# Row statistics through PSUM, transposes in two banks, two of sixteen scalings on another engine: one change to a 30-step FFN chain

**Profiler page.** One profiled execution on the slowest core, in us unless ns is written; L12 is line 12 of the kernel. 1 busy time (PEld: TensorE's weight loads), 2 busy tenths in 40 slices (PEclk: granted clock), 3 DMA queues, 4 the chain that ended last, 5 costly groups with the idle time before them and its releaser, 6 DMA issues.

```text
span 1864.2 us, 39526 instructions
## 1 busy us (share of the span) xinstructions
PE 1577.8 (85%) x10393; PEld 1269.4 (68%) x10393; DVE 1541.3 (83%) x5562; ACT 1210.6 (65%) x2556; POOL 1318.3 (71%) x1164
## 2 busy tenths in 40 slices
PE   3664199999999999999999999676549979999998
PEld 2553177777777777777777777565447768989986
DVE  5998999999999999999999999599993523444539
ACT  3775387777777778777777777277613335556652
POOL 3775377777877778877778777467647777755564
PEclk9998599999999999999999999899957999999999
DMA  9200000000000000000000000000021222222264
GB/s 267 84 0 1 1 1 0 0 0 0 0 0 0 0 0 0 0 0 0 0 0 0 0 0 0 0 2 0 8 89 52 67 76 83 87 75 71 69 189 127
DMA packets 81988, 62.84 MB, mean 34 GB/s; under 512 B 12752, under 2 KB 71120, under 8 KB 81936
## 3 DMA queue, kind: packets, MB, share of 16 engines
q1 hardware_dynamic: 72848, 43.48, 8.4%
q0 software_dynamic: 9088, 18.76, 3.0%
HBM read 28.89 MB, written 33.32 MB: 33 GB/s over the span
## 4 chain that ended last, share of the span: by engine, by line
DVE 39%; issue 27%; POOL 16%; PE 14%; ACT 2%; SPq 1%; DMA 1%; DVEq 1%; POOLq 0%; ACTq 0%
DVE cst L523 19%; POOL rows_in L1019 6%; DVE TH L515 6%; PE ps L1180 4%; PE ps L1169 4%; DVE vd L537 4%; POOL rows_out L1262 3%; POOL rstd L321 2%; POOL spare L338 2%; DVE X L1307 2%; PE ps L662 1%; DVE ps L507 1%; DVE vdd L546 1%; POOL nr L331 1%; POOL spare L330 1%
## 5 line engine op out<-in xcount | busy, mean ns | idle before, releaser
L662 PE MATMUL ps<-WT,GTr 128*128 128x128 f32 x3840 | 559.0, 289 | 0.0
L662 PEld LDWEIGHTS ps<-WT,GTr 128*128 128x128 f32 x3840 | 467.3, 192 | 109.6 <-issue 109.6
L639 POOL TENSOR_TENSOR vr<-vvar,half 128x16 f32<-128x16 f32 x120 | 348.0, 2900 | 190.7 <-DVE vvar L556 190.7
L644 POOL TENSOR_TENSOR wide<-wide,vr 128x512 f32<-128x512 f32 x360 | 418.9, 1191 | 9.4
L596 ACT ACTIVATE wide<-TH 128x512 f32<-128x512 f32 x480 | 307.3, 640 | 169.4 <-PE ps L675 86.9
L523 DVE BATCH_NORM_STATS2 cst<-wide 128x6 f32<-128x128 f32 x1920 | 411.9, 274 | 2.0 <-ACT wide L596 2.0
L675 PE MATMUL ps<-ident,wide 128*128 128x128 f32 x1920 | 297.3, 278 | 95.3 <-POOL wide L644 91.6
L601 ACT COPY GTr<-ps 128x512 f32<-128x512 f32 x480 | 281.5, 587 | 77.5 <-PE ps L675 77.4
L515 DVE TENSOR_TENSOR TH<-ps,TH 128x512 f32<-128x512 f32 x480 | 322.5, 672 | 0.0
L675 PEld LDWEIGHTS ps<-ident,wide 128*128 128x128 f32 x1920 | 221.9, 142 | 117.9 <-issue 53.2
L590 ACT ACTIVATE TH<-ps 128x512 f32<-128x512 f32 x480 | 285.7, 595 | 10.5 <-DVE ps L507 10.5
(11 more groups left out here) (186 smaller groups left out, 2338.2 us busy)
## 6 DMA issues: line engine op xcount, KB each, us to landing
small<-rows_in SPq DMA_DIRECT2D x78, 130.0 KB, 2.2
rows_in<-empty SPq DMA_DIRECT2D x2, 4940.0 KB, 20.1
X<-in_x SPq DMA_DIRECT2D x8, 512.0 KB, 7.4
wide<-rows_out SPq DMA_DIRECT2D x16, 256.0 KB, 5.3
spare<-rows_out SPq DMA_DIRECT2D x16, 256.0 KB, 4.8
out<-X SPq DMA_DIRECT2D x16, 256.0 KB, 2.3
rows_out<-cap,ydst POOLq DMA_INDIRECT x156, 2.3
spare<-in_L_ffn_W1p SPq DMA_DIRECT2D x8, 256.0 KB, 5.5
```

The source lines that it names most:

```text
L639: nc.gpsimd.tensor_tensor(vr[:, k, :], vvar[:, k, :], half[:, 0:16], ALU.pow).then_inc(fs["pow"], 1)
L644: nc.gpsimd.tensor_tensor(gg, gg, vr[:, k, lo:hi].unsqueeze(2).broadcast_to([P, hi - lo, C]), ALU.mult).then_inc(fs["scaled_p"], 1)
L662: last = nc.tensor.matmul(ps[:, j, i * C:(i + 1) * C], GTr[:, 4 * r + j, i * P:(i + 1) * P], WT[:], start=False, stop=(i == 3), skip_group ...
```

**Starting point.**

- time, median of 3 runs: 1868.84 us (1868.73 to 1870.01)
- span of the profiled execution, first to last instruction: 1864.2 us
- VectorE busy in the span: 1541.3 us (83%)
- TensorE busy: 1577.8 us (85%)
- ScalarE busy: 1210.6 us (65%)
- GpSimd busy: 1318.3 us (71%)
- granted TensorE clock, mean over the span: 0.953

**Task.**

```python
def _L0_ffn_ref(x, ln_w, ln_b, W, b):
    def step(h, _):
        h = h + 0.01 * jnp.tanh(h)
        h = h * jax.nn.sigmoid(h)
        h = _layernorm(h, ln_w, ln_b)      # (h - mu) * rsqrt(var + 1e-5) * w + bias
        h = jnp.einsum('bsc,dc->bsd', h, W) + b
        return (h, None)
    x, _ = jax.lax.scan(step, x, None, length=30)
    return x
x = x + _L0_gnn_ref(_layernorm(x, axis=-1), adj, L0_gnn_W, L0_gnn_a)
x = x + _L0_ffn_ref(_layernorm(x, axis=-1), L0_ffn_ln_w, L0_ffn_ln_b, L0_ffn_W, L0_ffn_b)
x = x + _L1_gnn_ref(_layernorm(x, axis=-1), adj, L1_gnn_W, L1_gnn_a)
x = x + _L1_ffn_ref(...)                   # shared and routed experts
```

**Modification.** Of VectorE's scaling of tiles 14 and 15 nothing is left; ScalarE does it with two activations. The sums of the two half-row means and of the two half-row second moments go into PSUM bank 6, as does a second copy of the mean's deviation, so that each VectorE statistics step reads at most one operand from SBUF. The variance is kept as C times its value, and the weights carry the factor of sqrt(C). The transposes use banks 4 and 5 by turns, and each waits for the copy two groups earlier.

```diff
+        STATS = 6
+        vsum = ps[:, STATS, 0:64].rearrange("p (k t u) -> p k t u", k=2, u=2)
         vd = sb("vd", [P, 2, 16])
-        vs2 = sb("vs2", [P, 2, 16])
+        vd_ps = ps[:, STATS, 64:96].rearrange("p (k t) -> p k t", k=2)
         vdd = sb("vdd", [P, 2, 16])
-        vv = sb("vv", [P, 2, 16])
...
                 if lag1:
                     v.wait_ge(fs["bn"], M * 16 + 16)
-                    nc.vector.tensor_tensor(vd[:, k, :], f6[:, :, 1], f6[:, :, 4], ALU.subtract).then_inc(fs["var"], 1)
-                    nc.vector.tensor_tensor(vs2[:, k, :], f6[:, :, 2], f6[:, :, 5], ALU.add).then_inc(fs["var"], 1)
-                if lag2:
-                    v.wait_ge(fs["pow"], L - 1)
-                    gg = GG[:, (r - 2) % 4].rearrange("p j (t c) -> p (j t) c", t=4)[:, POOL_SCALES:16, :]
-                    nc.vector.tensor_tensor(gg, gg, vr[:, r % 2, POOL_SCALES:16].unsqueeze(2).broadcast_to([P, 16 - POOL_SCALES, C]),
-                                            ALU.mult).then_inc(fs["scaled_v"], 1)
-                if lag1:
-                    v.wait_ge(fs["var"], M * 5 + 1)
-                    nc.vector.tensor_tensor(vdd[:, k, :], vd[:, k, :], vd[:, k, :], ALU.mult).then_inc(fs["var"], 1)
-                    v.wait_ge(fs["var"], M * 5 + 2)
-                    nc.vector.tensor_scalar(vv[:, k, :], vs2[:, k, :], 1.0 / C, EPS, ALU.mult,
-                                            ALU.add).then_inc(fs["var"], 1)
+                    pairs = f6.rearrange("p t (o u) -> p t u o", o=2)[:, :, 1:3, :]
+                    nc.vector.tensor_reduce(vsum[:, k], pairs, AX.X, ALU.add).then_inc(fs["var"], 1)
                 if hps:
                     bn(L, 1 - k, r, 0)
                 if lag1:
-                    v.wait_ge(fs["var"], M * 5 + 4)
+                    v.wait_ge(fs["var"], M * 4 + 1)
+                    nc.vector.scalar_tensor_tensor(out=vd[:, k, :], in0=vsum[:, k, :, 0], scalar=-0.5, in1=f6[:, :, 1],
+                                                   op0=ALU.mult, op1=ALU.add)
+                    nc.vector.scalar_tensor_tensor(out=vd_ps[:, k, :], in0=vsum[:, k, :, 0], scalar=-0.5, in1=f6[:, :, 1],
+                                                   op0=ALU.mult, op1=ALU.add).then_inc(fs["var"], 1)
+                    v.wait_ge(fs["var"], M * 4 + 2)
+                    nc.vector.scalar_tensor_tensor(out=vdd[:, k, :], in0=vd[:, k, :], scalar=float(C), in1=vd_ps[:, k, :],
+                                                   op0=ALU.mult, op1=ALU.mult).then_inc(fs["var"], 1)
+                    v.wait_ge(fs["var"], M * 4 + 3)
...
-                    nc.vector.scalar_tensor_tensor(out=vvar[:, k, :], in0=vdd[:, k, :], scalar=0.25, in1=vv[:, k, :],
-                                                   op0=ALU.mult, op1=ALU.add).then_inc(fs["var"], 1)
+                    nc.vector.scalar_tensor_tensor(out=vvar[:, k, :], in0=vsum[:, k, :, 1], scalar=C * EPS,
+                                                   in1=vdd[:, k, :], op0=ALU.add, op1=ALU.add).then_inc(fs["var"], 1)
...
-                nc.scalar.copy(GTr[:, 4 * r + j, :], ps[:, 4 + j, :]).then_inc(fs["gt"], 1)
+                nc.scalar.copy(GTr[:, 4 * r + j, :], ps[:, 4 + j % 2, :]).then_inc(fs["gt"], 1)
+
+            def scale(M, r):
+                a_.wait_ge(fs["pow"], M + 1)
+                for t in range(POOL_SCALES, 16):
+                    gg = GG[:, r, t // 4, (t % 4) * C:(t % 4 + 1) * C]
+                    last = nc.scalar.activation(gg, gg, ACT.Copy, scale=vr[:, r % 2, t:t + 1])
+                last.then_inc(fs["scaled_a"], 1)
...
+                    if lag2 and j == 1:
+                        scale(L - 2, (r - 2) % SETS)
                     if lag2:
                         copy(L - 2, (r - 2) % SETS, j)
...
-                p.wait_ge(fs["var"], M * 5 + 5)
+                p.wait_ge(fs["var"], M * 4 + 4)
...
-                    t_.wait_ge(fs["scaled_v"], M + 1)
-                if not (isinstance(M, int) and M < 1):
-                    t_.wait_ge(fs["gt"], (M - 1) * 4 + (j + 1))
+                    t_.wait_ge(fs["scaled_a"], M + 1)
+                if not (isinstance(M, int) and M < 1 and j < 2):
+                    t_.wait_ge(fs["gt"], M * 4 + (j - 1))
                 for i in range(4):
-                    last = nc.tensor.transpose(ps[:, 4 + j, i * P:(i + 1) * P], GG[:, r, j, i * C:(i + 1) * C], ident[:])
+                    last = nc.tensor.transpose(ps[:, 4 + j % 2, i * P:(i + 1) * P], GG[:, r, j, i * C:(i + 1) * C], ident[:])
...
-            link(nc.vector.tensor_scalar(fWc[:], fWw[:], fmean[:], HS, ALU.subtract, ALU.mult))
+            link(nc.vector.tensor_scalar(fWc[:], fWw[:], fmean[:], HS * C ** 0.5, ALU.subtract, ALU.mult))
```

More of the change, by code:

```diff
@@ L180, in build_program @@
         fs = {k: sem(f"f_{k}") for k in
-              "st1 st2 ve rs rh z0 z tanh hp silu bn var pow scaled_p scaled_v tr gt out".split()}
+              "st1 st2 ve rs rh z0 z tanh hp silu bn var pow scaled_p scaled_a tr gt out".split()}
         es = {k: sem(f"e_{k}") for k in
@@ L509, in first, with slot @@
                 last.then_inc(fs["z0"], 1)
-            def slot(L, r, hps=True, lag1=True, lag2=True, firsts=False):
+            def slot(L, r, hps=True, lag1=True, firsts=False):
                 def hp(j):
@@ L568, in chain_vector @@
                     chain_stats(v, L + 2)
-                slot(L, L, lag1=L >= 1, lag2=L >= 2, firsts=L < SETS - 1)
+                slot(L, L, lag1=L >= 1, firsts=L < SETS - 1)
             with v.Fori(1, ITERS) as it:
@@ L573, in chain_vector @@
             slot(NS, 0, hps=False)
-            slot(NS + 1, 1, hps=False, lag1=False)
             for gidx in range(G):
@@ L623, in chain_scalar @@
             for r in (2, 3):
+                scale(NS - SETS + r, r)
                 for j in range(4):
@@ L634, in slot @@
                 k = r % 2
-                p.wait_ge(fs["var"], M * 5 + 5)
+                p.wait_ge(fs["var"], M * 4 + 4)
                 if not (isinstance(M, int) and M < 2):
-                    p.wait_ge(fs["scaled_v"], M - 1)
+                    p.wait_ge(fs["scaled_a"], M - 1)
                     p.wait_ge(fs["scaled_p"], M * 3 - 3)
```

**Outcome.** Run time went down by 4.3%.

The changed kernel took 1788.87 us (median of four runs, 1787.80 to 1790.59), beside 1869.42 us for the kernel before, now also over four runs: a ratio of 0.9572, 95% interval 0.9559 to 0.9586, or 80.6 us less. The span of the profiled execution fell from 1864.2 to 1785.6 us.

A forecast was written before the change was run, and what follows sets the result against it. TensorE was to replace VectorE as the limit: 7.96 - 7.36 = 0.60 us a slot, less about 0.05 for remaining waits, times 120 slots is 66 us off 1868.8, giving 1803 us, range 1784 to 1836.

The forecast's parts named there:

- VectorE sets the pace, by waiting for GpSimd: Chain, old kernel: VectorE busy all 300.00 us, partly standing still while two-operand SBUF steps wait for GpSimd; slot 7.96 us.
- The whole wait, 1.70 us: VectorE's scaling of two tiles in each slot: 1.70 us during GpSimd's scalings, 0.41 begun later; 1.70 us counted as gone.
- VectorE's need: VectorE per slot after the change: 1.70 us gone, at most 0.4 us added by five small statistics steps, about 6.7 us.
- its wait for VectorE: GpSimd per slot: needs 2.90 + 3.52 us, 6.5 with hand-overs, and was to lose its wait for VectorE.
- At most one SBUF operand a step: VectorE's statistics steps: each gets at most one SBUF operand, since two-operand steps seem to wait for GpSimd's instruction in progress.
- TensorE becomes the limit at 1.84 us a group, 7.36 us a slot: Chain after the change: 1.84 us from one bias matmul to the next, four making a 7.36 us slot, 0.60 us less.
- 0.05 us a slot for remaining waits: Chain slot: about 0.05 us taken off the 0.60 us gain for waits expected to remain.
- The rival, ScalarE's two scalings holding back the copies: In-order scalings wait for the power, delay copies and two-bank transposes: slot 8.2 us, about 1898 us; chance of slower 0.07.
- the 0.4 us assumed: ScalarE per slot: two added scalings put at 0.4 us together, on top of 6.2 us, making 6.6.

**Why the prediction was right.**

The prediction said 1803 us, between 1784 and 1836, and faster; the kernel took 1788.87 us, 80.6 us less than before.

The main cause: before, VectorE set a slot of 8.00 us (one step of the chain for a quarter of the rows), because in each slot it stood still for GpSimd for 1.8 us; the change took that waiting away, and TensorE's own 7.36 us became the slot (150 groups of four tiles in 300 us before, 163 after). Over 120 slots this is 74.4 us, measured from the first power to the last.

- *VectorE sets the pace, by waiting for GpSimd.* Right. A VectorE step with two operands in SBUF, begun while a GpSimd scaling runs, waits. In the kernel before three such steps of a slot took 0.61 us (the statistics' subtraction), 1.11 (their addition) and 0.82 (the scaling) in the mean, against 0.17, 0.17 and 0.41 unhindered: 1.8 us of waiting, without which the 8.00 us of VectorE would be 6.2, under TensorE's 7.36. In the changed kernel, with the scaling of two tiles put back on VectorE and both operands in SBUF, that instruction took 816 ns in the mean, with the small one in PSUM 420 ns. The Trainium skill, on the page "SBUF — State Buffer", section "Who interferes with whom", says that a VectorE instruction with two SBUF inputs contends with a GpSimd instruction that reads SBUF, and one with at most one such input, outside the two-port modes, does not. These two runs agree.

- *The whole wait, 1.70 us, was booked on the scaling.* This was too simple, and harmless only because the change dealt with the statistics too. The 1.70 us were one slot's; in the mean the scaling took 0.82 us, and the addition waited longer. With the scaling moved to ScalarE and nothing else changed, the kernel took 1827.14 us, only 45 us less: the wait passed on to the squaring (1.43 us) or the addition (1.51 us) of the statistics. About 1.75 of the 1.8 us of waiting a slot were still there, and what was gained is about the scaling's own work. VectorE's need was put at 6.7 us a slot and is 6.4 (261.93 us of 300, at 7.36 us a slot); both are under TensorE's, so the forecast did not hang on it. Nor did GpSimd lose its wait for VectorE, as forecast (59.1 us of 300 before, 37.9 after); under TensorE's slot that cost nothing. With the new statistics and two transpose banks, but the scaling left on VectorE, it took 1796.73 us, 76 us less. So most of the gain comes with the statistics. The two banks were not tried alone, but with the scaling alone moved it was VectorE that stayed busy for all of 300 us, and VectorE does not use them. The two do not add up, since TensorE's 7.36 us ends both.

- *At most one SBUF operand a step is what frees VectorE.* This holds for the single instruction and not for the gain. With the sums and the deviation back in SBUF the changed kernel took 1790.18 us, as good as with PSUM. The change also replaced the early subtraction and addition by one reduction and moved the other steps behind a group's bn_stats, close to the variance that GpSimd waits for; at that time GpSimd has ended its scalings, and two-operand steps take 0.17 to 0.18 us. To run them at that time was enough. With all these steps in front of the group's bn_stats, the variance with them, the kernel took 1789.68 us, and they again began where the scalings ended. Whether PSUM operands would have been enough while GpSimd scales was not tried for these steps; only the reduction runs in that time, and it takes 0.22 us.

- *TensorE becomes the limit at 1.84 us a group, 7.36 us a slot.* Right to the hundredth. Without the bias matmul of each group the kernel took 1688.21 us, with 6.56 us a slot; ScalarE was then busy for all of 300 us, GpSimd for 291.37 and VectorE for 290.29.

- *0.05 us a slot for remaining waits.* Not needed: in 300 us the transposes have no idle time in front of them, and the bias matmuls' weight loads waited 0.3 us for another engine, so the two transpose banks cost nothing that can be seen. Nor was the old slot 7.96 us, as one pair of powers had it, but 8.00 in the mean of a longer window. Together these are 0.09 us a slot, some 11 us of 120 slots, most of the 14 us by which the forecast was high.

- *The end of the chain was left out of the sum.* It gave 6.2 us. Before, VectorE's last scaling waited 3.10 us for the last power with the output's adds behind it, TensorE was idle for 6.54 us, and from the last power to the last add it took 27.0 us; after, 20.8 us. It takes both parts of the change: 24.2 us with the scaling moved alone, 27.6 us with everything but the scaling.

- *The rival, ScalarE's two scalings holding back the copies.* It did not happen. ScalarE's two scalings take 0.69 us a slot, more than the 0.4 us assumed, and ScalarE is busy for 279.85 us of 300, 6.9 us a slot in place of 6.6; but the copies' only idle time of note is 19.6 us, in which they wait for transposes.

**What to carry to other kernels.**

A wait that shows up as the length of one instruction need not go away with that instruction: look for the next one in the queue with the same kind of operands, and at what the other engine does at that moment. Two remedies are open, to change where the operands lie, or to place the steps where the other engine is idle anyway; right in front of what that engine waits for is such a place. Here the first halved one instruction (816 to 420 ns) without changing the kernel's time, and the second was enough for the time. And add up every engine's own time first: the gain here ended at TensorE's 7.36 us, whichever part of the change had brought VectorE below it.

**What the runs showed of the hardware.**

The wait between VectorE and GpSimd goes both ways. With the scaling of two tiles on VectorE and both operands in SBUF, GpSimd's own scaling of six tiles took 1606 ns in the mean, against 1470 with one operand in PSUM. The same section of the Trainium skill says that the order of issue decides who is blocked. The trace agrees: where VectorE's scaling began before the last of GpSimd's three (in one slot, at 611.45 us), it took 0.42 us and GpSimd's three 3.65; where it began after (in the next, at 618.82 us), it took 1.32 us and GpSimd's three 3.46.

TensorE's idle time at the end of the chain costs twice. In the kernel before it was idle for 6.54 us, and the eight matmuls after it took 2.08 us, against 1.16 elsewhere. The windows view of that end in the kernel before, whole and then for the 4 us behind the idle time, and below it in the changed kernel, has the granted clock as the third figure from the right:

```profile
1171.00:1197.00 26.00, 22.13 (x136) 17.01 (x136) 11.14 (x18) 4.10 (x7) 5.58 (x4) 0.87 0.00 1
1174.00:1178.00 4.00, 3.91 (x15) 2.73 (x15) 2.43 (x4) 0.43 (x1) 2.66 (x3) 0.50 0.00 0
```

```profile
1097.50:1118.40 20.90, 20.02 (x137) 15.42 (x136) 10.01 (x16) 5.27 (x10) 6.41 (x5) 1.00 0.00 1
```

It was 0.50 behind the idle time, TensorE's lower level of 1.2 GHz, and 0.87 in the mean of the stretch; in the changed kernel, without the idle time, it was 1.00, 2.4 GHz throughout.
